# Attention and routed experts on one core: the first stack split on Vector and copied by two queues

### What does this kernel compute?

```python
def reference(x, Wq, Wk, Wv, centroids, gamma, beta, W1, b1, W2, b2):   # x: (8, 512, 256) f32
    x = x + layernorm(attention(layernorm(x), Wq, Wk, Wv))
    x = x + layernorm(experts(layernorm(x), centroids, gamma, beta, W1, b1, W2, b2))
    return x
# attention: 16 heads of 16, q and k scaled by a factor of the batch number ("rope"),
#   softmax(q k^T / 4) v, for 8 batches of 512 tokens
# experts: argmax(feats @ centroids.T) picks one of 8; y = feats' + relu(h @ W1.T + b1) @ W2.T + b2
#   with h a layernorm of feats; out = alpha * y + (1 - alpha) * feats
```

### Which lines change?

Six things change, all ahead of the main loop or in its bookkeeping. There are 18 idle products instead of 22. The first batch's tiles are transposed one by one, each after its own normalisation, both chunks of a tile together. Vector makes the second and third part of jobs 0 and 1, which Scalar and GpSimd made; Scalar's queue copies the second part of k as well as that of q, and Sync's queue has two copies fewer. The second batch's input is loaded at the start into `x_res`, the room of the residual, instead of into `x_in` after the transposes; its statistics come before the splitting on Vector, and Scalar normalises it from `x_res` into `x_in`. GpSimd scales the second batch before its parts. In the lead, the second batch's transposes come after tiles 11 and 13 (before: 14 and 15), and the first maxima after tile 16 (before: 17).

```diff
-WARM = 22
+WARM = 18
@@ sp_batch
+            if first:
+                sp.wait_ge(s_normed, 2 * TILES)
             sp_load_residual(sp, b)
@@ block.sync
                 sp.dma_start(tile, src.rearrange("(c p) n -> p c n", p=P)).then_inc(s_const, 16)
+            sp.dma_start(x_res[:], x_tiled[1]).then_inc(s_x_next, 16)
...
-            sp_load_x(sp, 1)
             sp_stack(sp, 0, 0, 0, (0,), (0,))
-            sp_stack(sp, 0, 0, 0, (1,), (0, 1))
+            sp_stack(sp, 0, 0, 0, (1,), (0,))
             sp_stack(sp, 0, 0, 0, (0,), (2,))
             sp_stack(sp, 0, 0, 0, (1,), (2,))
             sp_stack(sp, 0, 0, 1)
@@ TensorE
+        def pe_first_normed_t(pe):
+
+            for t in range(TILES):
+                pe.wait_ge(s_normed, t + 1)
+                for c in range(CHUNKS):
+                    last = nc.tensor.transpose(misc[1 - c][:, t * P:(t + 1) * P], x_in[:, t, c * P:(c + 1) * P], ident)
+                    if t == TILES - 1:
+                        last.then_inc(s_nT_ps, 1)
@@ pe_lead_jobs
-            if tile_no == 14:
+            if tile_no == 11:
...
-            if tile_no == 15:
+            if tile_no == 13:
...
-            if tile_no == 17:
+            if tile_no == 16:
@@ block.tensor
-            pe.wait_ge(s_normed, TILES)
-            pe_normed_t(0)
-            pe_normed_t(1)
+            pe_first_normed_t(pe)
@@ block.scalar
-            for half in range(2):
-                for job in (2 * half, 2 * half + 1):
-                    act_part(act, 0, job, 1 - job % 2)
-                for job in (2 * half, 2 * half + 1):
-                    act_part2(act, 0, job)
-                if half == 0:
-                    sp_stack(act, 0, 0, 0, (0,), (1,))
+            act_part(act, 0, 0, 1)
+            act_part(act, 0, 1, 0)
+            sp_stack(act, 0, 0, 0, (0,), (1,))
+            act_part(act, 0, 2, 1)
+            sp_stack(act, 0, 0, 0, (1,), (1,))
+            act_part(act, 0, 3, 0)
+            act_part2(act, 0, 2)
+            act_part2(act, 0, 3)
             for pair in range(2):
                 act_values(act, 0, 0, pair, 1 - pair)
+            act.wait_ge(s_scale[0], 2)
+            act.wait_ge(s_nT_ps, 2)
             for t in range(TILES):
-                act_normed(act, 1, t)
+                act_normalise(0, t, x_in[:, t, :], x_res[:, t, :], s_normed)
@@ Vector
+        def dve_parts(dve, job):
+
+            dve.wait_ge(s_rest, job + 1)
+            nc.vector.tensor_copy(parts[:, job, 1, :], rest[:, job % 2, :]).then_inc(s_part2, 1)
+            dve.wait_ge(s_part2, job + 1)
+            nc.vector.tensor_tensor(parts[:, job, 2, :], rest[:, job % 2, :], parts[:, job, 1, :],
+                                    ALU.subtract).then_inc(s_part3, 1)
@@ block.vector
-            dve.wait_ge(s_const, 16 * LOADS)
-            for job in range(4):
-                dve_rest(dve, 0, job, 1 - job % 2)
-            dve.wait_ge(s_x, 32)
+            dve.wait_ge(s_x_next, 16)
             for t in range(TILES):
-                dve_stats(0, t, x_in[:, t, :], s_xst)
+                dve_stats(0, t, x_res[:, t, :], s_xst)
             dve.wait_ge(s_scale[0], 1)
             dve_moments(dve, 0, 1, s_xst, s_xmom)
+            dve.wait_ge(s_const, 16 * LOADS)
+            for job in range(2):
+                dve_rest(dve, 0, job, 1 - job % 2)
+                dve_parts(dve, job)
+            for job in range(2, 4):
+                dve_rest(dve, 0, job, 1 - job % 2)
             for tile_no in range(LEAD):
                 dve_max_tile(dve, tile_no)
-                if tile_no == 17:
+                if tile_no == 16:
@@ block.gpsimd
             pool_scale(pool, 0, 0, s_xmom, 0)
-            for job in range(4):
+            pool_scale(pool, 0, 1, s_xmom, 3)
+            for job in range(2, 4):
                 pool_parts(pool, 0, job, both=False)
-            pool_scale(pool, 0, 1, s_xmom, 3)
```

More of the change, by code:

```diff
@@ L189, in build @@
         s_x = sem("s_x")
+        s_x_next = sem("s_x_next")
         s_res = sem("s_res")
@@ L1293, in dve_between @@
                     t = X_STATS_AT.index(at)
-                    dve.wait_ge(s_x, 16 * (b + 3))
+                    dve.wait_ge(s_x, 16 * (b + 2))
                     dve_stats(0, t, x_in[:, t, :], s_xst)
```

### What does the profiler show before the change?

The page is one execution under the profiler, slowest core; times in us unless marked ns, Lnnn a source line. Parts: engine busy times, 40 slices in busy tenths (PEclk is TensorE's granted clock), DMA queues, the critical chain, the costliest instruction groups (busy, mean ns, idle before and its releaser), DMA issues.

```text
span 823.5 us, 14470 instructions
## 1 busy us (share of the span) xinstructions
PE 789.6 (96%) x4704; PEld 445.7 (54%) x4704; DVE 586.7 (71%) x1400; ACT 487.2 (59%) x1104; POOL 333.9 (41%) x530
## 2 busy tenths in 40 slices
PE   7799999999999999999999998899999999999994
PEld 3433333333433433433433432399999998888893
DVE  2898888788878878878878789564787544446542
ACT  2376767777777777777777667644344434454341
POOL 3212214514514505505504402345565555557532
PEclk9999999999999999999999999999999999999997
DMA  4423123223223124124114135687666786666640
GB/s 145 117 67 111 36 82 92 79 84 97 77 75 108 60 80 115 60 76 128 54 46 123 61 134 209 231 351 234 228 225 222 283 336 232 224 234 211 240 144 4
DMA packets 62659, 117.64 MB, mean 143 GB/s; under 512 B 9775, under 2 KB 48435, under 8 KB 56051
## 3 DMA queue, kind: packets, MB, share of 16 engines
q1 hardware_dynamic: 57305, 102.02, 37.3%
q0 software_dynamic: 4992, 14.43, 5.0%
q10 hardware_dynamic: 288, 0.26, 0.1%
HBM read 78.54 MB, written 13.50 MB: 112 GB/s over the span
## 4 chain that ended last, share of the span: by engine, by line
PE 86%; DVE 6%; ACT 3%; issue 1%; SPq 1%; DMA 1%; POOL 0%; POOLq 0%; DVEq 0%; ACTq 0%
PE value_bank L596 14%; PE score_bank L582 13%; PE keyed_bank L589 11%; PE score_bank L823 8%; PE misc L833 8%; PE keyed_bank L823 7%; PE value_bank L833 7%; PE misc L535 6%; PE misc L544 3%; DVE row_max L1237 3%; ACT store L1043 2%; PE misc L554 2%; PE score_bank L813 1%; PE misc L530 1%; PE score_bank L930 1%
## 5 line engine op out<-in xcount | busy, mean ns | idle before, releaser
L1237 DVE TENSOR_REDUCE row_max<-score_bank 128x1 f32<-128x512 f32 x512 | 335.2, 680 | 76.6 <-PE score_bank L582 73.6
L1043 ACT ACTIVATE store<-keyed_bank 128x512 f32<-128x512 f32 x512 | 292.8, 599 | 135.7 <-PE keyed_bank L589 132.6
L582 PE MATMUL score_bank<-store 96*128 96x512 bf16 x512 | 194.7, 385 | 6.6 <-DVE row_max L1237 4.0
L589 PE MATMUL keyed_bank<-store 99*128 99x512 bf16 x512 | 194.1, 382 | 5.9 <-ACT store L1043 4.6
L582 PEld LDWEIGHTS score_bank<-store 96*128 96x128 bf16 x512 | 49.4, 97 | 156.2 <-DVE row_max L1237 115.7
L596 PE MATMUL value_bank<-store,values 128*32 128x512 f32 x992 | 132.1, 605 | 0.1
L589 PEld LDWEIGHTS keyed_bank<-store 99*128 99x128 bf16 x512 | 49.6, 98 | 90.0 <-ACT store L1043 61.1
L1095 ACT ACTIVATE store<-score_bank,wqkv_room 128x128 f32<-128x128 f32 x152 | 43.6, 376 | 63.2 <-PE score_bank L823 63.2
L1686 POOL TENSOR_TENSOR parts<-rest,parts 128x512 bf16<-128x512 f32 x32 | 37.0, 1158 | 102.6 <-ACT parts L1006 101.5
L833 PE MATMUL misc<-store 128*128 x304 | 68.8, 380 | 0.0
L1095 ACT ACTIVATE store<-keyed_bank,wqkv_room 128x128 f32<-128x128 f32 x128 | 36.4, 369 | 53.3 <-PE keyed_bank L823 53.3
(11 more groups left out here) (215 smaller groups left out, 1012.7 us busy)
## 6 DMA issues: line engine op xcount, KB each, us to landing
store<-w1t SPq DMA_DIRECT2D x26, 1024.0 KB, 6.3
store<-parts SPq DMA_DIRECT2D x190, 128.0 KB, 2.4
values<-w1t SPq DMA_DIRECT2D x13, 1024.0 KB, 4.9
store<-w2t SPq DMA_DIRECT2D x12, 1024.0 KB, 8.2
rows_dram<-rows SPq DMA_DIRECT2D x8, 1024.0 KB, 4.5
wqkv_room<-pack SPq DMA_DIRECT2D x39, 134.0 KB, 5.7
x_in<-x SPq DMA_DIRECT2D x8, 512.0 KB, 3.8
x_res<-x SPq DMA_DIRECT2D x8, 512.0 KB, 3.8
```

The costliest lines, as they stand in the source:

```text
L582: nc.tensor.matmul(score_bank[bank][:], QS[0:STACK, par, head, t * P:(t + 1) * P], KS[0:STACK, par, head, :], start=True, stop=True).then_ ...
L589: nc.tensor.matmul(keyed_bank[i % 2][:], KS[0:FULL, par, head, t * P:(t + 1) * P], QS[0:FULL, par, head, :], start=True, stop=True).then_i ...
L1043: nc.scalar.activation(probs[:, g % 2, j, c, :], keyed_bank[i % 2][:], ACT.Exp).then_inc(s_exp, 1)
L1237: nc.vector.reduce_max(row_max[:, k, i:i + 1], score_bank[score_place(i)[0]][:], AX).then_inc(s_rowmax, 1)
```

### How long did it take before?

| | before |
|---|---|
| median of 3 runs | 823.74 us (823.71 to 825.29) |
| profiled execution | 825.24 us, its span 823.5 us |
| TensorE busy | 789.6 us (96%) |
| Vector busy | 586.7 us (71%) |
| Scalar busy | 487.2 us (59%) |
| GpSimd busy | 333.9 us (41%) |
| mean granted TensorE clock | 0.993 |

### What happened to the run time?

Change in run time: -0.17%.

Measured over 17 executions each, the changed kernel takes 823.63 us (821.64 to 825.72) against 825.12 us (823.20 to 826.22): a ratio of 0.9983 with a 95% interval of 0.9975 to 0.9991, or 1.5 us faster. The forecast gain was 3.0 us. The forecast time, 820.7 us with a range up to 823.0 us, lies 2.9 us under the measured one: half of that is the gain that stayed away, the other half that the kernel before was taken at 823.7 us from 3 executions, where 17 give 825.12 us. The mean granted clock is 0.993 in both profiled executions.

The account below looks back on a forecast made before the run. The first 41 us were taken as bound by a chain through the first stack, from idle products to Vector's row maxima; 0.8 + 1.3 + 0.9 = 3.0 us off 823.7 us gave 820.7 us, range 819.3 to 823.0.

Parts of the forecast that it names:

- Idle products: Ahead of the transposes: the last seven go at 0.20 us each, so four fewer free TensorE 0.8 us earlier.
- transposing them singly adds nothing: First batch's transposes: they still find all tiles ready, the fourth at 9.74 us, so taking them singly gains nothing.
- slow pace of the idle products: Start of the kernel: the first fifteen idle products run at 0.40 us each, against 0.20 us later.
- The stack: First stack's copies: two leave Sync's queue, its last issue comes 1.3 us earlier, landing still takes 2.69 us; gain 1.3 us.
- The lead: Score tiles before the main loop: 0.6 us for one tile less plus half of Vector's 0.59 us idle; gain 0.9 us.
- Kept to the end: After the main loop's start: the rest follows rigidly, so the whole 3.0 us lasts to the end.
- The way to slower: Projections: with less work ahead TensorE drops to the slow pace, they double, time about 826 us; chance of slower 0.06.

### Why the forecast had the direction and twice the size

The forecast added three gains: 0.8 us from four idle products fewer, 1.3 us from two copies moved off Sync's queue, 0.9 us from the lead (the 24 score tiles ahead of the main loop, with what lies between them), in all 3.0 us. The measured gain is 1.5 us, a ratio of 0.9983 (0.9975 to 0.9991). The forecast time of 820.7 us also took the kernel before at 823.7 us, the median of 3 executions; 17 give 825.12 us, and these 1.4 us are no matter of the mechanism. The main cause of the missing gain is that the copies, issued 1.3 us sooner, landed only 0.16 us sooner, because they then waited in the DMA engines: 1.1 us of the 1.5 us that are missing.

**Idle products: about right.** With 22 of them put back the changed kernel takes 824.41 us instead of 823.63 us, 0.8 us more (1.4 us by the ratios to the kernel before). The starts of the projections in single traces scatter by about as much as this: 11.70 to 12.97 us with 22 products in three traces, 11.01 to 11.90 us with 18 in seven. The forecast also said that all tiles are normalised before the transposes begin, so that transposing them singly adds nothing. In the profiled execution of the change this held: the fourth was ready at 9.72 us and the transposes began near 9.9 us. In four other traces with 18 idle products the transposes could begin at 8.96 to 9.57 us, ahead of the fourth tile (ready at 9.73 to 9.93 us); the single transposing let them end there an estimated 0.3 to 0.5 us sooner than if all had waited for that tile. The forecast's slow pace of the idle products, 0.40 us each, is 0.43 us in the trace; its sum does not use it.

**The stack: the step that failed, and the main cause of the shortfall.** The step was that issuing the last copy 1.3 us sooner lets it land 1.3 us sooner, in an unchanged 2.69 us. It was issued 1.3 us sooner relative to the projections, and it took 3.83 us to land, so the first score tile gained 0.16 us (11.37 us from the first projection instead of 11.53 us). Before, Sync's issue (0.65 us for each 128 KB) and the DMA engines were almost in step, with the engines' share at 0.95 and 1.01 in the last two stretches of 2 us ahead of the landing. With two queues the share stands at 1.06 to 1.13 from 19 to 25 us at 247 to 275 GB/s: the copies wait in the engines. Three runs show it. With the making and copying as before, the way from the first projection to the first score tile is 11.56 us. With only k's two copies back on Sync's queue, the last copy is issued 1.2 us later, lands in 2.60 us, and the way is 11.35 us. With two useless copies more and Sync's issue unchanged, landing takes 4.09 us; 0.5 us more had been expected of them, and 0.26 us came, so the direction is shown and the size only roughly. The views are of busy time by stretch (stretch, length, busy us of PE, PEld, DVE, ACT, POOL, then granted clock, DMA share, GB/s). The kernel before:

```profile
19.00:21.00 2.00, 1.38 (x4) 0.31 (x2) 0.67 (x1) 1.19 (x2) 1.25 (x2) 1.00 0.95 274
21.00:23.00 2.00, 1.86 (x8) 1.44 (x8) 1.96 (x6) 1.36 (x3) 1.17 (x2) 1.00 1.01 251
```

The changed kernel:

```profile
19.00:21.00 2.00, 2.00 (x9) 1.44 (x8) 0.77 (x2) 1.38 (x3) 0.42 (x1) 1.00 1.07 275
21.00:23.00 2.00, 0.12 (x1) 0.00 (x0) 0.00 (x0) 0.85 (x2) 1.84 (x2) 1.00 1.13 254
23.00:25.00 2.00, 1.85 (x9) 1.46 (x10) 1.41 (x3) 0.00 (x0) 0.00 (x0) 1.00 1.06 247
```

The changed kernel with k's two copies back on Sync's queue:

```profile
21.00:23.00 2.00, 0.25 (x2) 0.00 (x0) 0.00 (x0) 0.98 (x2) 1.97 (x2) 1.00 0.76 210
23.00:25.00 2.00, 1.75 (x8) 1.36 (x9) 1.31 (x3) 0.00 (x0) 0.00 (x0) 1.00 0.71 199
```

The Trainium skill, "DMA: Bandwidth & Descriptors", section "Issuing engines are not separate DMA queues", states that copies started by different engines run on the same 16 DMA engines and interleave, and that starting them on several engines saves only the sequencer's issue time. The traces agree: the second queue saved 1.2 us of issue and nothing of the arrival (11.37 us to the first score tile with two queues for k, 11.35 us with one).

**Outside the span: a cost the forecast did not have.** The measured time less the profile's span is 1.8 us before and 2.16 us after. It is 1.8 us in each of the three kernels in which Vector does not split (two of them with other parts of the change) and 2.14 to 2.19 us in each of the eight in which it does, one of them with k's copies back on Sync's queue (2.18 us). So Vector's splitting goes along with 0.36 us that no line of the trace shows; why is open.

**The lead: right by the traces.** From the first score tile to the first keyed product, with which the main loop begins, it took 15.60 us instead of 16.35 us, 0.75 us less where 0.9 us had been forecast, and with the old places put back 16.34 us and 1.1 us more of time. The new places alone, on the kernel before, took 15.42 us, but the time of that kernel fell by 0.1 us only, from 824.65 to 824.55 us, so what the lead is worth in time is not settled. In the profiled execution of the change Vector's row maxima end last ahead of the main loop, no longer the copy of the maxima; in the profiled executions with 22 idle products and with the stack part back it is that copy again.

**Kept to the end: not wholly.** The forecast let every gain at the start of the main loop last to the end. The first keyed product came 2.1 us earlier (38.75 us, before 40.85 us), the span was 1.5 us shorter. Ten traces show where spans can still part: from the first keyed product to the first transpose of the last batch's rows all eight changed kernels that have a trace took 482.8 us (before 483.1 us; 484.7 us in the one with a stretch at half clock at 490 us), and from the experts' first products to the end all ten took 283.0 to 283.4 us. The piece between, on which Scalar waits for the copy of small weights, took from 15.6 to 17.3 us: 16.4 us before, 17.3 us in the changed kernel.

**The sum.** With what the traces have for each term it is 0.8 + 0.2 + 0.75 - 0.36 = 1.4 us, and 1.5 us was measured. That it closes so well is partly luck, as the single runs do not add up in this way. With the whole stack part undone the kernel took 822.16 us, 1.5 us less than the change. By its way from the first projection to the first keyed product (27.61 us, in the change 26.97 us) and the time outside the span it should have taken 0.3 us more. With only k's copies back on Sync's queue the kernel took 821.88 us, 1.75 us less than the change, with the same way within 0.1 us. In both, the profiled execution makes up its lead over the change on the way into the expert stage (15.6 and 15.7 us there, in the change 17.3 us). Whether the change causes the longer wait or it falls so in single executions is not shown: there is one trace of each kernel, and the other changed kernels took 15.6 to 16.5 us there.

**Was it the clock?** Vector's split lets the projections and values end sooner while the stack arrives as before, so TensorE waits 2.0 us at once (before: 0.76 and 1.36 us apart). In two of the profiled executions, those with 22 idle products and with two more copies, the clock fell to half right after that wait, and the lead took 17.70 and 18.05 us instead of 15.60 us. In three others, the changed kernel's among them, it did not fall there after a wait of 2.0 us. The higher clock does go along with the lower time: it was 0.995 or more in 5 of 17 executions of the change, which took 822.5 us on average against 824.0 us for the other 12, in 4 of 5 with the stack part undone, and in 5 of 6 with k's copies back on Sync's queue. But filling the wait does not bring it about. Four filling products gave 822.80 us with two queues, not distinct from the change by the ratios (0.9978 and 0.9983), and 822.95 us with one queue, 1.1 us more than without them. So the wait is not shown to be what costs the rest, and why the kernels with the stack part or k's copies put back are 1.5 and 1.75 us faster than the change stays open.

**The way to slower** that was named, projections at half the clock after less work ahead of them, did not come about: the first pair took 2.00 us after as before.

### What carries over to other kernels?

When a chain runs over a row of copies, look at the share of the DMA engines beside the issue time. Here it was near 1.0, and a second issuing queue moved the wait from the sequencer into the engines and bought 0.2 us of 1.3 us. A producer made faster ahead of a transfer that stays full gathers TensorE's idle time into one wait; in two of five traces with such a wait the clock was at half behind it, and the lead took 2.1 and 2.5 us longer. A gain at the start also has to be followed through the later waits: 0.9 us of 2.35 us were lost at one copy 490 us further on. For changes of 0.1 to 0.2%, a path length read from several traces tells more than one span, since single executions of the changed kernel ran from 821.64 to 825.72 us. And a base of three executions can be off by as much as the gain, here by 1.4 us.

### What did the runs show of the hardware that was not expected?

- The same 22 idle products, started at 3.29 us, ended at 11.16 us in one execution and at 9.89 us in another; projections began at 11.70 to 12.97 us with 22 and at 11.01 to 11.90 us with 18. The Trainium skill, "TensorE: Matmul & The Clock Gate", Part 1, states that the number of slow products at the start varies from run to run with the phase of the clock's control at kernel start; the traces agree.
- Stretches at half clock lay at other places in each execution: from 33.1 us in the kernel before, from 29.2 us after, at 23.5 and 30.4 us with 22 idle products, none in the lead with the stack part back, and none in the lead but one at 490 us with the lead's places alone.
- The way of a 128 KB copy from issue to landing on Sync's queue grew from 2.3 us to 4.0 us within one execution of the changed kernel as the engines filled.
- Vector made a bf16 second part of 128x512 in 0.43 us, where 0.7 us had been assumed and Scalar took 0.62 us.
- The part of the time outside the profile's span differed by 0.36 us between kernels with and without Vector's splitting, while the averages of the kernels of one sort lay within 0.05 us of each other.
- The copy of an expert's small weights on the way into the expert stage kept Scalar waiting 2.76 us in the kernel before, 3.66 us in the changed one and 1.80 us with the stack part back.
